# Scan and attention in one block: the first half's rows are normalised and split during the scan

**Profiler page.** How to read it: one execution, slowest core, us unless ns; L and a number is a source line. 1 busy time by engine, 2 the same in 40 slices (tenths; PEclk the granted TensorE clock), 3 DMA queues, 4 the chain that set the end, 5 groups by cost and what they waited for, 6 DMA issues and landing times. The chain is left out here.

```text
span 888.3 us, 12013 instructions
## 1 busy us (share of the span) xinstructions
PE 778.9 (88%) x4034; PEld 571.4 (64%) x4056; DVE 643.5 (72%) x1075; ACT 450.3 (51%) x960; POOL 354.0 (40%) x188
## 2 busy tenths in 40 slices
PE   6973787787787479999999999999679999999995
PEld 2431333333333367889889888987657979797975
DVE  5799999989998657774776677577378463636365
ACT  3556655675654246672764566366454151514241
POOL 9048898979985077120211112021153030303130
PEclk9996999999998869999999999999889999999999
DMA  8000000000000020000010000000121120202001
GB/s 295 2 1 1 0 1 0 0 1 0 0 1 1 0 95 24 25 25 24 25 48 26 24 24 28 21 26 29 36 89 56 34 65 26 71 18 71 18 0 48
DMA packets 10906, 28.38 MB, mean 32 GB/s; under 512 B 1648, under 2 KB 3184, under 8 KB 10736
## 3 DMA queue, kind: packets, MB, share of 16 engines
q1 hardware_dynamic: 10864, 27.86, 9.5%
HBM read 26.80 MB, written 1.05 MB: 31 GB/s over the span
## 5 line engine op out<-in xcount | busy, mean ns | idle before, releaser
L233 POOL TENSOR_TENSOR m_ring<-m_du,m_b_sb 128x1024 f32<-128x1024 f32 x64 | 152.5, 2400 | 21.2 <-ACT m_b_sb L444 18.8
L848 POOL TENSOR_TENSOR a_wl<-raw,a_wh 128x1024 fp32r<-128x1024 f32 x20 | 49.3, 2471 | 277.2 <-ACT a_wh L1037 277.2
L599 DVE TENSOR_TENSOR_SCAN m_ring<-ps,m_ring 128x1024 f32<-128x1024 f32 x64 | 145.0, 2280 | 2.9 <-ACT ps L476 2.6
L328 PE MATMUL ps<-m_ring,ident 128*128 128x512 f32 x256 | 132.1, 632 | 0.5 <-DVE m_ring L604 0.4
L1311 POOL TENSOR_TENSOR e_wl<-raw,e_wh 128x512 fp32r<-128x512 f32 (+1 forms) x55 | 57.1, 1045 | 164.5 <-ACT e_wh L1427 89.0
L683 PE MATMUL ps<-e_rms_hi,e_wh 128*128 128x512 f32 x200 | 86.8, 434 | 4.4 <-ACT e_sg L1440 4.4
L476 ACT ACTIVATE ps<-m_delta,m_negA 128x510 f32<-128x510 f32 x128 | 82.8, 683 | 6.5 <-DVE ps L592 3.3
L328 PEld LDWEIGHTS ps<-m_ring,ident 128*128 128x128 f32 x256 | 51.7, 202 | 44.7 <-issue 42.1
L685 PE MATMUL ps<-e_rms_hi,e_wl 128*128 128x512 f32 x200 | 79.5, 398 | 0.0
L684 PE MATMUL ps<-e_rms_lo,e_wh 128*128 128x512 f32 x200 | 78.9, 395 | 0.0
L444 ACT ACTIVATE m_b_sb<-ps 128x512 f32<-128x512 f32 x64 | 38.0, 594 | 70.4 <-PE ps L272 67.5
(11 more groups left out here) (200 smaller groups left out, 2179.4 us busy)
## 6 DMA issues: line engine op xcount, KB each, us to landing
raw<-in_expert_w SPq DMA_DIRECT2D x30, 384.0 KB, 3.0
raw<-in_attn_w SPq DMA_DIRECT2D x20, 512.0 KB, 3.3
m_xT<-in_xT SPq DMA_DIRECT2D x2, 512.0 KB, 5.7
x<-in_x_tok SPq DMA_DIRECT2D x1, 1024.0 KB, 10.3
out<-hid SPq DMA_DIRECT2D x8, 128.0 KB, 2.0
m_w_x<-in_w_x SPq DMA_DIRECT2D x1, 512.0 KB, 6.9
m_w_in<-in_w_in SPq DMA_DIRECT2D x1, 512.0 KB, 7.8
m_w_out<-in_w_out SPq DMA_DIRECT2D x1, 512.0 KB, 8.5
```

What stands on the lines that cost most here:

```text
L233: nc.gpsimd.tensor_tensor(split(slot(n)), du[:, pair_of(ph):pair_of(ph) + 2, halves(ph)], b_sb[:, n % B_BUFS:n % B_BUFS + 1, :].to_broadca ...
L328: nc.tensor.matmul(ps[:, Y_BANK + c, :], ident[:, :], slot(n)[:, c * HALF:(c + 1) * HALF], start=False, stop=False, skip_group_check=True) ...
L599: nc.vector.tensor_tensor_scan(slot(n), dA_of(n), slot(n), 0.0, ALU.mult, ALU.add).then_inc(scan_done, 1)
L848: nc.gpsimd.tensor_tensor(w[1][:, j, :], raw[:, j, :], w[0][:, j, :].bitcast(F32), ALU.subtract).then_inc(w_done, 1)
```

**Old kernel.**

| | before |
|---|---|
| median of 3 runs (range) | 887.17 us (885.48 to 889.11) |
| the profiled execution: its own time / its span | 890.0 us / 888.3 us |
| PE busy | 778.9 us (88%) |
| DVE busy | 643.5 us (72%) |
| ACT busy | 450.3 us (51%) |
| POOL busy | 354.0 us (40%) |
| the group with the scan itself (VectorE, 64 instructions) | 145.0 us, 2280 ns each |
| mean granted TensorE clock | 0.956 of full speed |

**Task.**

```python
def step(h, inp):                       # Mamba: the scan, 512 channels x 16 states
    dA_t, dBx_t = inp
    h = dA_t * h + dBx_t
    return (h, h)
...
y = jnp.einsum('bles,bls->ble', hs, Cm) + xc * Dp
y = y * jax.nn.silu(z)
return jnp.einsum('ble,de->bld', y, W_out)
...
x = _layernorm(x + _L0_attn_ref(x, ...))          # (x - mean) / sqrt(var + 1e-5)
...
x = rmsnorm(hidden_states, ln1_w)                 # x * rsqrt(mean(x * x) + 1e-6) * w
q, k, v = projections of x; scores = q k^T * scale; causal softmax; p v; output projection
hid = hidden_states + attn_out
```

**Modification.** The two blocks become one, without the barrier between them; the attention's buffers lie over dead ones of the scan (`Space`), and `raw`'s fifth part holds `w_out` until the experts' weights come. In the scan:

- ScalarE and GpSimd split the attention's weights (after units 36, 39, 42, 45 on ScalarE, after the last unit on GpSimd).
- TensorE adds x to an output tile by an identity matmul in the same PSUM group. Output matmuls stand after six units instead of four: four whole tiles (34, 37, 40, 43) and, after 51 and 55, two tiles each of the second half, with the first two of their four channel chunks; ScalarE puts these sums into `hid`, and TensorE takes them up again later by an identity matmul.
- VectorE takes the statistics of tiles 0 to 3 between units. The layer norm's root and that of layer norm and RMS norm together come from one pair of Ln and Exp on ScalarE and one Newton step (the mean square of a normalised row is var / (var + eps), so the second root is taken from the variance). ScalarE scales rows 0 to 3, TensorE transposes them after units 60 and 61, and their two halves are split right after the last unit.
- The product with C of unit 60 moves from GpSimd to VectorE.
- After the scan the second half follows; its layer-normed rows come from GpSimd, and so does the copy to `hid`. The first four projection units read only first-half tokens, in four PSUM banks (1, 4, 6, 7), and TensorE issues three of them before the second half's transposes.

```diff
+OUT_AFTER = (34, 37, 40, 43, 51, 55)
+PACK_AFTER = (36, 39, 42, 45)
+STATS_BEHIND, ROOTS_AFTER = 7, 53
+SCALE_AFTER = (55, 56, 57, 58)
...
+    def turn(self, pe, half, c):
+        for k in range(TT // 2):
+            i = half * TT // 2 + k
+            if c == 0:
+                pe.wait_ge(self.xr_ready, i + 1)
+            mm = self.nc.tensor.transpose(self.ps[:, self.BANK[half][c], k * P:(k + 1) * P],
+                                          self.keep["x1"][:, i, c * P:(c + 1) * P], self.keep["ident"][:])
+        mm.then_inc(self.turned, 1)
+    def high(self, act, half, c):
+        act.wait_ge(self.turned, 2 * half + c + 1)
+        self.nc.scalar.activation(self.hi[:, c, half * HALF:(half + 1) * HALF], self.ps[:, self.BANK[half][c], :],
+                                  ACT.Copy, scale=self.keep["ln1"][:, c:c + 1]).then_inc(self.hi_done, 1)
+    def low(self, dve, half, c):
+        toks = slice(half * HALF, (half + 1) * HALF)
+        dve.wait_ge(self.hi_done, 2 * half + c + 1)
+        self.nc.vector.scalar_tensor_tensor(out=self.lo[:, c, toks], in0=self.ps[:, self.BANK[half][c], :],
+                                            scalar=self.keep["ln1"][:, c:c + 1], in1=self.hi[:, c, toks].bitcast(F32),
+                                            op0=ALU.mult, op1=ALU.subtract).then_inc(self.lo_done, 1)
...
     def by_pool(n):
-        return n % 4 == 0
+        return n % 4 == 0 and n < BY_POOL * 4
...
+        for j in range(GH):
+            pool.wait_ge(wh_done, j + 1)
+            nc.gpsimd.tensor_tensor(space.w[1][:, j, :], keep["raw"][:, j, :], space.w[0][:, j, :].bitcast(F32),
+                                    ALU.subtract).then_inc(w_done, 1)
+        for half in range(2):
+            pool.wait_ge(turned, 2 * half + 2)
+            pool.wait_ge(newton, 4 * half + 4)
+            for i in range(half * TT // 2, (half + 1) * TT // 2):
+                nc.gpsimd.tensor_scalar(x1[:, i, :], hid[:, i, :], stats[:, i, 0:1], norm[:, 1, 0, i:i + 1],
+                                        ALU.subtract, ALU.mult).then_inc(kept, 1)
+        pool.wait_ge(kept, TT)
...
+        def out_between(k):
+            pe.wait_ge(b_sb_ready, OUT_AFTER[k] + B_AHEAD + 1)
+            if k == 0:
+                pe.wait_ge(ld_wo, 16)
+                pe.wait_ge(ld_xt, 16)
+            both = k >= TT // 2
+            for i in range(2 * k - TT // 2, 2 * k - TT // 2 + 2) if both else (k,):
+                cols = slice((i % 2) * D, (i % 2 + 1) * D) if both else slice(0, D)
+                nc.tensor.matmul(ps[:, B_BANK, cols], ident[:], x1[:, i, :], start=not (both and i % 2), stop=False,
+                                 skip_group_check=True)
+                for c in range(2 if both else EC):
+                    mm = out_part(i, c, B_BANK, cols)
+            mm.then_inc(o_ready, 1)
+        def first_parts(i):
+            if i == 4:
+                pe.wait_ge(lo_done, 1)
...
+        for n in range(UNITS):
+            step(n)
+            if n in OUT_AFTER:
+                out_between(OUT_AFTER.index(n))
+            if n == UNITS - 4:
+                pe.wait_ge(b_sb_ready, UNITS)
+                rows.turn(pe, 0, 0)
+            if n == UNITS - 3:
+                pe.wait_ge(scan_done, UNITS - 1)
+                rows.turn(pe, 0, 1)
+                pe.wait_ge(o_free, N_OUT)
+                first_parts(5)
+        for i in (6, 7, 4):
+            first_parts(i)
+        late = range(TT // 2, TT)
+        for c in range(2, EC):
+            pe.wait_ge(y_done, 2 * PHASES - EC + c + 1)
+            for i in late:
+                mm = out_part(i, c, LATE_BANK[i], slice(0, D))
                 if c == EC - 1:
                     mm.then_inc(o_ready, 1)
...
+        def roots(half):
+            of = norm[:, :, :, tiles_of(half)]
+            act.wait_ge(var_ready, 2 * half + 2)
+            nc.scalar.activation(of[:, 1], of[:, 0], ACT.Ln).then_inc(log_done, 1)
+            act.wait_ge(log_done, half + 1)
+            nc.scalar.activation(of[:, 1], of[:, 1], ACT.Exp, scale=-0.5).then_inc(root_ready, 1)
+        def scale_row(i):
+            act.wait_ge(shift_ready, 1)
+            nc.scalar.activation(x1[:, i, :], hid[:, i, :], ACT.Identity, bias=norm[:, 2, 0, i:i + 1],
+                                 scale=norm[:, 1, 1, i:i + 1]).then_inc(xr_ready, 1)
...
+                pack(PACK_AFTER.index(n))
+            if n == ROOTS_AFTER:
+                roots(0)
+            if n in SCALE_AFTER:
+                scale_row(SCALE_AFTER.index(n))
+        act.wait_ge(keep["ld_ln1"], 16)
+        act.wait_ge(dbx_ready, UNITS)
+        rows.high(act, 0, 0)
+        rows.high(act, 0, 1)
+        for i in range(TT // 2, TT):
+            keep_row(i)
+        roots(1)
...
+            of = tiles_of(half)
+            dve.wait_ge(ag, of.stop)
+            nc.vector.tensor_scalar(norm[:, 0, 0, of], stats[:, of, 1], LN_EPS, None, ALU.add
+                                    ).then_inc(var_ready, 1)
+            nc.vector.tensor_scalar(norm[:, 0, 1, of], stats[:, of, 1], 1.0 + RMS_EPS, LN_EPS * RMS_EPS,
+                                    ALU.mult, ALU.add).then_inc(var_ready, 1)
+        def newton_step(half):
+            of = norm[:, :, :, tiles_of(half)]
+            var, r, t = of[:, 0], of[:, 1], of[:, 3]
+            dve.wait_ge(root_ready, half + 1)
+            nc.vector.tensor_tensor(t, r, r, ALU.mult).then_inc(newton, 1)
+            dve.wait_ge(newton, 4 * half + 1)
+            nc.vector.tensor_tensor(t, t, var, ALU.mult).then_inc(newton, 1)
+            dve.wait_ge(newton, 4 * half + 2)
+            nc.vector.tensor_scalar(t, t, -0.5, 1.5, ALU.mult, ALU.add).then_inc(newton, 1)
+            dve.wait_ge(newton, 4 * half + 3)
+            nc.vector.tensor_tensor(r, r, t, ALU.mult).then_inc(newton, 1)
...
+        for n in range(UNITS):
+            scan(n)
+            if n >= NS and n % NS == 1:
+                finish_y(phase(n) - 1)
+            if n and not by_pool(n - 1):
+                times_c(n - 1)
+            if n - STATS_BEHIND in OUT_AFTER[:TT // 2]:
+                i = OUT_AFTER.index(n - STATS_BEHIND)
+                dve.wait_ge(o_free, i + 1)
+                row_stats(i, hid[:, i, :])
+            if n == ROOTS_AFTER - 1:
+                variances(0)
+            if n == ROOTS_AFTER + 1:
+                newton_step(0)
+                dve.wait_ge(newton, 4)
+                of = tiles_of(0)
+                nc.vector.scalar_tensor_tensor(out=norm[:, 2, 0, of], in0=stats[:, of, 0], scalar=-1.0,
+                                               in1=norm[:, 1, 1, of], op0=ALU.mult, op1=ALU.mult
+                                               ).then_inc(shift_ready, 1)
+        times_c(UNITS - 1)
+        rows.low(dve, 0, 0)
+        rows.low(dve, 0, 1)
+        finish_y(PHASES - 1)
+        for i in range(TT // 2, TT):
+            dve.wait_ge(o_ready, N_OUT + 1 + i - TT // 2)
+            row_stats(i, ps[:, LATE_BANK[i], 0:D])
+        variances(1)
+        newton_step(1)
+        dve.wait_ge(newton, 8)
+        dve.wait_ge(x_kept, TT // 2)
+        for i in range(TT // 2, TT):
+            nc.vector.tensor_scalar(x1[:, i, :], hid[:, i, :], stats[:, i, 0:1], norm[:, 1, 1, i:i + 1],
+                                    ALU.subtract, ALU.mult).then_inc(xr_ready, 1)
...
+    FIRST_UNITS = ((0, 1), (2, 4), (4, 6), (5, 7), (1, 0), (3, 1), (6, 0), (7, 1))
+    FIRST = len(FIRST_UNITS)
...
+        pe.wait_ge(w_done, 1)
+        first(0)
+        pe.wait_ge(rows.lo_done, 2)
+        first(1)
+        pe.wait_ge(w_done, 2)
+        pe.wait_ge(keep["x_kept"], 3)
+        first(2)
+        for c in range(DC):
+            rows.turn(pe, 1, c)
+        pe.wait_ge(keep["x_kept"], 4)
+        first(3)
+        pe.wait_ge(r_free, 2)
+        scores(0, 0, 0)
+        scores(1, 0, 1)
+        pe.wait_ge(rows.lo_done, 4)
+        first(4)
+        first(5)
+        for s in range(6, FIRST):
+            pe.wait_ge(r_free, s - 1)
+            first(s)
```

More of the change, by code:

```diff
@@ L64, in sb, with mamba_block @@
+def mamba_block(nc, ctx, d, keep, ps, space, rows):
     def sb(name, shape, dt=F32):
@@ L158, in split, with tiles_of @@
         return columns.rearrange("p (c t) -> p c t", c=2)
-    def out_bank(i):
-        return B_BANK if i < TT // 2 else i
+    LATE_BANK = {4: 0, 5: 5, 6: 6, 7: 7}
+    N_OUT = len(OUT_AFTER)
+    def tiles_of(half):
+        return slice(half * TT // 2, (half + 1) * TT // 2)
+    norm = keep["norm"]
     def taps(c, k):
@@ new lines, in sync @@
+    def sync(sp):
+        with sp.Fori(1, NG + 1) as g:
+            for j in range(GH):
+                sp.wait_ge(w_done, g * GH + (j + 1 - GH))
+                sp.dma_start(raw[:, j, :], d["attn_w"][bass.ds(g * GH + j, 1)].rearrange("a p n -> (a p) n")
+                             ).then_inc(ld_w[j], 16)
+        sp.dma_start(keep["ln2"][:], d["ln2"]).then_inc(keep["ld_small"], 16)
+        sp.dma_start(keep["gate"][:], d["gate"]).then_inc(keep["ld_small"], 16)
```

(230 more changed lines are left out.)

1331 lines of the change are left out of this document (558 added, 773 removed).

**Predicted.** The prediction took the uncovered 27 us chain between scan and attention as the place to gain: 22 us gained with the sum, less 8 us paid in the scan, is 14 us, giving 873 us, 80% range 865 to 882.

**Effect.** The kernel now needs 1.6% less time.

| | before | changed |
|---|---|---|
| median (range) | 887.31 us of 4 (885.48 to 889.11) | 873.06 us of 4 (872.47 to 874.63) |
| ratio, 95% interval | | 0.9838 [0.982, 0.9857] |
| the profiled execution: own time / span | 890.0 / 888.3 us | 873.29 / 871.6 us |
| DVE waits inside the scan for its other engines, 184 to 290 us | 9.8 us | 13.6 us |
| mean granted TensorE clock | 0.956 | 0.969 |

The kernel became 14.3 us faster by the medians. The two profiled executions lie 16.7 us apart; a second profile of the changed kernel, beside the experiments, has a span of 873.5 us, so single traces of one kernel differ by about 2 us.

A forecast was written before the change was run, and what follows sets the result against it.

The forecast's parts named there:

- the chain between the scan and the attention: From VectorE's last products (293.69) to the first projection (320.48): 27 us, none covered by other work; about 6 remain.
- the gain and the price: After the scan, 19 to 21 us gained, 22 with the sum; inside the scan, about 10 us at full price, 8 net.
- The exposed chain: Between last products and first projection: from 27 us about 6 remain, some 4 of second-half work, plus 2 of late turns.
- the output matmuls that no longer stand ahead of the last sum: Eight output matmuls (from 289.95) taken from ahead of the last sum should give about 2 us.
- the slow matmuls: At the start of the projections, TensorE's first nine matmuls take 0.63 us where later ones take 0.40.
- The price in the scan: VectorE has almost no slack in the scan; added work costs about 10 us at full price, 8 after waits.
- The statistics: Four statistics added to VectorE in the scan cost 2.4 us.
- the product taken from GpSimd: One product moved from GpSimd to VectorE in the scan costs 1.2 us.
- The variances and the Newton step: Variances and Newton steps on VectorE in the scan cost 1.5 us.
- The inserts and ScalarE's new work: In the scan, six output tiles with an extra matmul each, instead of four: about 4 us; ScalarE's packs and rows: perhaps 1.
- The discount of two microseconds for work that falls into waits: Of about 10 us added to the scan, two should land in waits that exist already, so 8.
- The way to slower: ScalarE's 1.05 us packs delay decays, each new TensorE insert stalls 3 us, second-half chain exposed: 893 us; slower by over 0.5%: 0.04.

**Why the prediction was right, and where it was not.**

873 us was predicted (865 to 882), 873.06 measured (874.2 in a second measurement beside another set of runs). The place was right: the chain between the scan and the attention set the gain. But the fit to a tenth of a microsecond is luck: the gain and the price were each about 3 us too small, and the two errors cancel.

**The main cause.** In the kernel before, 31.7 us passed between VectorE's last product of the scan and the first projection of the attention, with TensorE busy for 14.2 of them; in the changed kernel it is 6.6 us. That is 25.1 us won, against a last product that comes 11.25 us later. With the first half's rows put back behind the scan and no projection before the second half is split, the kernel took 879.4 us beside 874.2 for the changed one and 886.6 for the one before. So about 7 us come from the rest of the change taken as a whole (additions on TensorE, two joint root chains instead of three, no second scaling, no barrier, the attention's weights split during the scan, the output matmuls' new places), and about 5 us from first-half work in the scan together with projections that overlap the second half. The traces say the same: in that kernel the 31.7 us are 18.6 and the last product comes 5.4 us later, in the changed kernel they are 6.6 and it comes 11.25 us later. The 7 us were not split further by a run.

**The exposed chain.** Predicted: from 27 us between the products with z and the first projection about 6 remain, 2 for the late output matmuls and 4 for the part of the second half's chain that the projections do not cover. Measured: 26.8 and 5.1 us, in which TensorE is busy throughout with matmuls for the late output tiles and the last sum; of the second half's chain nothing is left ahead of the first projection. So 6 is near 5.1 for the wrong reasons. Predicted for the output matmuls that no longer stand ahead of the last sum: 2 us. Measured: from the last product's end to the products with z 4.9 us before and 1.5 now, 3.4 us. Together 25.1 us instead of 22. The clock came on top: in the kernel before, TensorE idled for 14.07 us ahead of its transposes, and the first nine projection matmuls ran at a granted clock of 0.50 (1.2 GHz), most starting 0.43 us apart, where later ones, at 1.00 (2.4 GHz), start 0.23 us apart. In the changed kernel TensorE works up to the first projection at a clock of 1.00 and stays there. From the first to the tenth of these matmuls it was 4.01 us and is 2.28, 1.7 us less, and between the first projection and the end of the attention the trace wins 2.0 us. The prediction named the slow matmuls and left them out of its sum.

**The price in the scan: the step that failed.** Predicted: 10 us at full price, 8 net. Measured: from the scan of unit 34 to that of unit 63, 14.7 us more (2.3 us had been won ahead of unit 34, and 1.2 came back after unit 63, so the last product ends 11.25 us later). The statistics were sized well as work (2.1 us for 2.4) and so was the product taken from GpSimd (1.1 for 1.2). The variances and the Newton step were taken at 1.5 us; they cost 5.2. Two of their operations, 128x4 and 128x8 elements, took 2.23 and 2.24 us because a GpSimd product had just begun; when GpSimd was made to wait for them, they took 0.16 and 0.17 us and the kernel 869.2 us, below every execution of the changed kernel. The Trainium skill states this under "SBUF — State Buffer", "Who interferes with whom": VectorE and GpSimd share one pair of SBUF ports as an exclusive lock, a VectorE instruction in a 2-port mode, or one with two SBUF inputs beside a GpSimd instruction that reads SBUF, takes part in it, and who comes second "fully blocks". The trace agrees: both ended within 0.03 us of the end of the GpSimd product. The inserts and ScalarE's new work were taken at 5 us (4 and 1). With the first half's work put back behind the scan VectorE's waits grew by 7.0 us; in the changed kernel by 6.0, as the statistics filled 2.0 of them and 1.0 came in behind unit 52. The discount of two microseconds for work that falls into waits came true in its size: from unit 34 to unit 52 the scan took 65.3 us with the four statistics and 65.5 without. But the waits that they filled were mostly new ones, made by the change itself. Nothing in the prediction stood for the 3.4 us won ahead of unit 34 and after unit 63, and no run looked for their cause; they are part of the luck.

**What the first half in the scan is worth.** The prediction counted it among what shortens the chain, and paid for it in the scan. The runs say that it is worth little by itself: with only the first half's work put back behind the scan the kernel lost 1.5 to 4.5 us (875.7 us); with the overlap taken away alone, so that no projection starts before the second half is split, the kernel took 880.3 us, 6 to 9 us more; and with both undone 879.4 us, no more than with the overlap undone. The early rows pay only because TensorE can use them while the second half is normalised. The overlap alone, with the first half still behind the scan, is worth 2.6 us by the ratios to 3.7 by the medians (879.4 to 875.7). The prediction let three projection units of 1.5 us hide a second-half chain of 8 us in part and kept 4 us exposed; with the overlap taken away 7.3 us of it came to light ahead of the first projection.

**The way to slower.** It had ScalarE's weight splits stall the scan and 3 us go at every new insert of output matmuls, 893 us. VectorE's two longest waits for TensorE between units 34 and 63 were 2.8 and 2.6 us, the others under 1.5. Its waits for ScalarE between units 34 and 63 were 1.6 us against 0.3 before. Without the two inserts of output matmuls for the second half the kernel took 873.5 us, the same as with them: 3.5 us came off the scan and 2.6 came back after it, and the 0.9 us between them is within the spread of the executions.

**What to carry to other kernels.**

When work is moved under a loop that an engine fills, list it by the SBUF operands as well as by time: a tiny operation on VectorE that starts just after a GpSimd instruction can cost that instruction's whole length (2.2 us for 0.16 here), and one wait on the engine with slack buys it back. Work done early is worth only what a waiting engine does with it: here the early half brought nothing until TensorE was let start on it, so try the overlap before the move. And work put into a full loop is not always paid for: four statistics of 0.53 us went into waits of the loop, while two tiny operations cost 4 us. A sum that hits the total still has to be checked term by term against the trace.

**What the runs showed of the hardware that was not expected.**

A VectorE operation of 128x4 elements that met a running GpSimd product of 128x1024 took 2.23 us instead of 0.16, and shows in the trace as busy, not as waiting. In the same trace other VectorE operations were not held up: a BATCH_NORM_STATS2 of 0.42 us at 246.89 ran inside two GpSimd products, and the scan at 250.74, with one input in PSUM, took its usual 2.28 us beside the GpSimd product from 250.06 to 252.42:

```profile
244.15 4.67 POOL L316 TENSOR_TENSOR m_ring<-m_du,m_b_sb 128x1024 f32<-128x1024 f32 x2
```

```profile
246.89 0.42 DVE L752 BATCH_NORM_STATS2 bn<-hid 128x6 f32<-128x256 f32 x1
```

Which operation is hit changes with small shifts: in a second trace of the changed kernel it was a TENSOR_SCALAR of the Newton step, 128x8, that took 2.24 us, and the TENSOR_TENSOR behind it took 0.17; without the two late inserts a TENSOR_TENSOR of the same step took 1.53 us and the next one 2.27.
